# Two attention layers: the batch loop written out, the first stack loads issued after the row maxima, and in the first layer the mask added by TensorE, maxima taken over blocks and rows normalised by ScalarE

### Which function is being tuned?

```python
q, k, v = split(x @ w_qkv.T + b_qkv)            # 16 heads of 16
q, k = rope(q), rope(k)
scores = einsum('bhqd,bhkd->bhqk', q, k) * scale
scores = where(tril, scores, finfo.min)
ex = exp(scores - max(scores, -1))
o = einsum('bhqk,bhkd->bhqd', ex / (sum(ex, -1) + 1e-08), v)
x = layernorm(x + o @ w_out.T + b_out)          # layer 1
x = layernorm(x + mixture_of_experts(x))        # layer 2, top 4 of 16
x = layernorm(x + attention(x))                 # layer 3, one key and value head, no mask
x = layernorm(x + sorted_glu(x))                # layer 4, top 1 of 8
```

### What was edited?

In both layers `over_batches` goes, and every engine's body is written out for each batch from -2 to 16, so that semaphore waits have constants. The first of four groups of stack loads moves from slot 4 to slot 5 of the SyncE queue, behind that slot's row maxima, and the waits for the DRAM copies go with it.

In the first layer the mask becomes 128 x 128 (bfloat16), and TensorE adds it to the diagonal block of each score tile by a matmul with a 128 x 128 identity. VectorE's four fused instructions per head become three plain maximum reductions: one over the three blocks of query blocks 0 and 1, which gives three maxima, and one each for query blocks 2 and 3; one small operation per four heads puts the blocks' maxima together. VectorE's normalisation of the output rows becomes a ScalarE activation with scale and bias in slots 13 and 14; the bias is made by one more small operation on VectorE and one on GpSimd.

```diff
-                mm = pe.matmul(m_ps[...], qs[...], kr, start=True, stop=True)
+                mm = pe.matmul(m_ps[:, m_bank(part), col:col + w], qs[0:MAX_ROW, hm, qb * P:(qb + 1) * P],
+                               kr, start=True, stop=not causal)
+                if causal:
+                    mm = pe.matmul(m_ps[:, m_bank(part), col + qb * P:col + w], ident16[:], mask[:],
+                                   start=False, stop=True)
...
-                over_batches(pe, body, -2, (2, 14), NB)
+                for b in range(-2, NB + 1):
+                    body(b)
...
+                        if causal and s in (13, 14) and exists(b - 1):
+                            i = s - 13
+                            act.wait_ge(rstd_made, 2 * ((b - 1) * 2 + i + 1))
+                            at(act, stored, (b - 1) * DMA)
+                            for n in (2 * i, 2 * i + 1):
+                                ins = act.activation(yo[:, n, :], hb[:, i, n - 2 * i, :], ACT.Identity,
+                                                     bias=offset[:, n:n + 1], scale=rstd[:, n:n + 1])
+                            ins.then_inc(y_normed, 1)
...
-                    def normalise(i):
-                        dve.wait_ge(rstd_made, (b - 1) * 2 + i + 1)
-                        at(dve, stored, (b - 1) * DMA)
-                        for t in range(2):
-                            n = 2 * i + t
-                            ins = dve.tensor_scalar(yo[:, n, :], hb[:, i, t, :], mv[:, n, 0:1], rstd[:, n:n + 1],
-                                                    ALU.subtract, ALU.mult)
-                        ins.then_inc(y_normed, 1)
...
-                                if causal:
-                                    ins = dve.tensor_tensor_reduce(junk[:, S * part + first:S * part + first + w], scores,
-                                                                   mask[:, S - w:S], 1.0, MASKED, ALU.add, ALU.max, col)
-                                else:
-                                    ins = dve.tensor_reduce(col, scores, AX.X, ALU.max)
+                                if not causal:
+                                    dve.wait_ge(m_scored, n + 1)
+                                    dve.tensor_reduce(col, m_ps[:, m_bank(part), :], AX.X, ALU.max).then_inc(m_reduced, 1)
+                                elif qb == 1:
+                                    dve.wait_ge(m_scored, n + 1)
+                                    scores = m_ps[:, m_bank(part), 0:3 * P].rearrange("p (i k) -> p i k", k=P)
+                                    dve.tensor_reduce(blocks[:, hm, :], scores, AX.X, ALU.max).then_inc(m_reduced, 1)
+                                elif qb >= 2:
+                                    if qb == 3 and hm % GH == GH - 1:
+                                        dve.wait_ge(m_reduced, n - 1)
+                                        four = blocks[:, hm - GH + 1:hm + 1, :]
+                                        dve.tensor_tensor(mx[...][:, :, 0:2],
+                                                          four[:, :, 0:2], spread(four, [[3, GH], [2, 2]]), ALU.max)
+                                    dve.wait_ge(m_scored, n + 1)
+                                    dve.tensor_reduce(col, m_ps[:, m_bank(part), 0:(qb + 1) * P], AX.X, ALU.max).then_inc(m_reduced, 1)
...
-                            sp.wait_ge(q_written, (b + 2) * DMA)
-                        if s in (4, 7, 11, 15) and exists(b + 1):
-                            gt = (4, 7, 11, 15).index(s)
+                        if s in (5, 7, 11, 15) and exists(b + 1):
+                            gt = (5, 7, 11, 15).index(s)
+                            if gt == 0:
+                                sp.wait_ge(q_written, (b + 2) * DMA)
+                                if causal:
+                                    sp.wait_ge(k_written, (b + 2) * DMA)
```

More of the change, by code:

```diff
@@ L73, in then @@
             self.eng.wait_ge(self.sem, self.n)
[L76 to L92, removed]
 def exists(b):
@@ L247, in attention_layer @@
             cs = sb("cos_sin", [P, 2, S])
-            mask = sb("causal_mask", [P, S], BF16)
-            junk = sb("junk", [P, NM * S], BF16)
+            mask = sb("causal_mask", [P, P], BF16)
+            ident16 = sb("identity_16", [P, P], BF16)
+            blocks = sb("block_max", [P, H, 3])
+            minus_mean = sb("minus_mean", [P, 4])
+            offset = sb("offset", [P, 4])
         def psum(n, banks):
@@ L333, in row_scores @@
                                 mm = pe.matmul(m_ps[:, m_bank(part), col:col + w], qs[0:MAX_ROW, hm, qb * P:(qb + 1) * P],
-                                               kr, start=True, stop=True)
+                                               kr, start=True, stop=not causal)
+                                if causal:
+                                    mm = pe.matmul(m_ps[:, m_bank(part), col + qb * P:col + w], ident16[:], mask[:],
+                                                   start=False, stop=True)
                                 if last_of_part[qb]:
@@ L526, in body @@
                             act.activation(dst, x0_ps[0:n, 0, :], ACT.Identity, bias=bqk[0:n, i:i + 1]).then_inc(qk_evac, 1)
-                over_batches(act, body, -2, (2, 14), NB)
+                for b in range(-2, NB + 1):
+                    body(b)
             @block.vector
@@ L626, in other_work @@
                                 chain.then(dve.bn_aggr(mv[:, 2 * i + 1, :], stats[:, 2 * i + 1, :]))
+                                if causal:
+                                    dve.tensor_scalar(minus_mean[:, 2 * i:2 * i + 2],
+                                                      mv[:, 2 * i:2 * i + 2, 0:1].rearrange("p t e -> p (t e)"),
+                                                      -1.0, None, ALU.mult)
                                 dve.tensor_scalar(veps[:, 2 * i:2 * i + 2],
@@ L629, in other_work @@
                                                   LN_EPS, None, ALU.add).then_inc(var_made, 1)
-                        if causal and qb == 3 and s in (13, 14) and exists(b - 1):
-                            normalise(s - 13)
                     if isinstance(b, int) and b == -2:
@@ L648, in body @@
                                 n = (bm * H + hm) * NM + part
-                                if causal:
-                                    if first == 0:
-                                        at(dve, m_reduced, n - NM + 1)
-                                        at_alone(dve, m_scored, n + 1, dve_passed)
-                                else:
-                                    dve.wait_ge(m_scored, n + 1)
-                                w = (qb + 1) * P if causal else S
-                                col = mx[:, hm * TB + qb:hm * TB + qb + 1]
@@ L658, in body @@
-                                scores = m_ps[:, m_bank(part), first:first + w]
-                                if causal:
-                                    ins = dve.tensor_tensor_reduce(junk[:, S * part + first:S * part + first + w], scores,
-                                                                   mask[:, S - w:S], 1.0, MASKED, ALU.add, ALU.max, col)
-                                else:
-                                    ins = dve.tensor_reduce(col, scores, AX.X, ALU.max)
-                                if last_of_part[qb]:
-                                    ins.then_inc(m_reduced, 1)
@@ L667, in _ @@
-                chain.per_two = 2 * (GROUPS * (3 if causal else 2) + 2 * 2)
-                over_batches(dve, body, -2, (2, 14), NB, chain)
+                                col = mx[:, hm * TB + qb:hm * TB + qb + 1]
+                                if not causal:
+                                    dve.wait_ge(m_scored, n + 1)
+                                    dve.tensor_reduce(col, m_ps[:, m_bank(part), :], AX.X, ALU.max).then_inc(m_reduced, 1)
[7 more added lines that the diff above has]
+                                        four = blocks[:, hm - GH + 1:hm + 1, :]
+                                        dve.tensor_tensor(mx[:, (hm - GH + 1) * TB:(hm + 1) * TB].rearrange("p (h q) -> p h q", q=TB)[:, :, 0:2],
+                                                          four[:, :, 0:2], spread(four, [[3, GH], [2, 2]]), ALU.max)
+                                    dve.wait_ge(m_scored, n + 1)
+                                    dve.tensor_reduce(col, m_ps[:, m_bank(part), 0:(qb + 1) * P], AX.X, ALU.max).then_inc(m_reduced, 1)
@@ L676, in _ @@
                 if causal:
+                    pool.memset(ident16[:], 1.0)
                     pool.memset(mask[:], 0.0).then_inc(const_made, 1)
                     pool.wait_ge(const_made, 2)
-                    pool.affine_select(out=mask[:], in_=mask[:], pattern=[[-1, S]], compare_op=ALU.is_ge,
-                                       fill=MASKED, base=384, channel_multiplier=1)
+                    pool.affine_select(out=mask[:], in_=mask[:], pattern=[[-1, P]], compare_op=ALU.is_ge,
```

(16 more changed lines are left out.)

### Where does the old version spend its time?

How to read it: one execution, slowest core, us unless ns; L and a number is a source line. 1 busy time by engine, 2 the same in 40 slices (tenths; PEclk the granted TensorE clock), 3 DMA queues, 4 the chain that set the end, 5 groups by cost and what they waited for, 6 DMA issues and landing times. The chain is left out here.

```text
span 3713.5 us, 68083 instructions
## 1 busy us (share of the span) xinstructions
PE 2963.6 (80%) x18456; PEld 2134.6 (57%) x18456; DVE 2288.4 (62%) x6534; ACT 1813.0 (49%) x3390; POOL 1550.7 (42%) x1687
## 2 busy tenths in 40 slices
PE   5888888888876566299999418999999999996575
PEld 3656555565655455199999404555555555555575
DVE  4677777777754344344444456877777777774466
ACT  2555455555543222166666434665665666662154
POOL 5454545454426666388788530011110110113556
PEclk8999999999887777599999758999999999996588
DMA  4655465646524545488888873222232232213432
GB/s 101 112 112 110 92 126 98 125 90 127 91 74 161 176 165 173 128 141 144 142 142 145 200 243 67 69 64 53 62 76 53 58 79 53 58 48 115 152 105 86
DMA packets 297202, 410.13 MB, mean 110 GB/s; under 512 B 37534, under 2 KB 243871, under 8 KB 287648
## 3 DMA queue, kind: packets, MB, share of 16 engines
q1 hardware_dynamic: 238880, 317.43, 35.3%
q0 software_dynamic: 57984, 88.91, 11.9%
HBM read 214.31 MB, written 189.27 MB: 109 GB/s over the span
## 5 line engine op out<-in xcount | busy, mean ns | idle before, releaser
L479 ACT ACTIVATE l_probs<-l_ps_exp 128x512 f32<-128x512 f32 (+1 forms) x1792 | 959.6, 568 | 745.8 <-PE l_ps_exp L353 728.5
L333 PE MATMUL l_ps_max<-l_k_stack,l_q_stack 126*128 126x512 f32 (+3 forms) x2048 | 762.5, 408 | 108.0 <-DVE l_row_max L660 72.5
L663 DVE TENSOR_REDUCE l_row_max<-l_ps_max 128x1 f32<-128x512 f32 x1024 | 683.1, 687 | 247.4 <-PE l_ps_max L333 214.2
L353 PE MATMUL l_ps_exp<-l_q_stack,l_k_stack 128*128 128x512 f32 (+3 forms) x2048 | 710.9, 390 | 56.9 <-DMA l_q_stack<-l_max_parts 41.8
L333 PEld LDWEIGHTS l_ps_max<-l_k_stack,l_q_stack 126*128 126x128 f32 x2048 | 386.5, 199 | 455.2 <-DVE l_row_max L663 261.0
L660 DVE CUSTOM_DVE_ANT_0 l_junk<-l_ps_max,l_causal_mask 128x128 bf16<-128x128 f32 (+3 forms) x1024 | 459.4, 483 | 251.4 <-PE l_ps_max L333 237.0
L353 PEld LDWEIGHTS l_ps_exp<-l_q_stack,l_k_stack 128*128 128x128 f32 x2048 | 405.0, 198 | 266.4 <-ACT l_probs L479 101.5
L377 PE MATMUL l_ps_o<-l_probs,l_v_ones 128*32 128x512 f32 (+3 forms) x4096 | 496.1, 558 | 15.6 <-ACT l_o_raw L471 12.1
L697 POOL TENSOR_SCALAR_AFFINE_SELECT l_probs<-l_probs 128x384 f32<-128x384 f32 (+1 forms) x512 | 204.4, 422 | 408.0 <-ACT l_probs L479 407.6
L724 POOL TENSOR_TENSOR l_x_residual<-l_x_residual,l_b_out 128x1024 f32<-128x1024 f32 x32 | 76.4, 2387 | 678.8 <-DMA l_x_residual<-x 678.8
L1734 POOL DMA_INDIRECT e_sorted_rows<-e_x_rows,e_positions x256 | 266.8, 1042 | 168.2 <-issue 143.2
(11 more groups left out here) (306 smaller groups left out, 6647.1 us busy)
## 6 DMA issues: line engine op xcount, KB each, us to landing
l_q_stack<-l_q_stacked SPq DMA_DIRECT2D x384, 128.0 KB, 3.9
e_x_tile<-e_sorted_rows SPq DMA_DIRECT2D x272, 138.0 KB
l_q_stacked<-l_q_parts SPq DMA_DIRECT2D x32, 1024.0 KB, 5.3
l_k_stack<-l_k_stacked SPq DMA_DIRECT2D x192, 128.0 KB, 6.0
l_x_to_turn<-x SPq DMA_DIRECT2D x32, 512.0 KB, 5.1
l_k_stacked<-l_k_parts SPq DMA_DIRECT2D x16, 1024.0 KB, 4.5
l_x_residual<-x SPq DMA_DIRECT2D x32, 512.0 KB, 4.5
x<-l_y_out SPq DMA_DIRECT2D x32, 512.0 KB, 4.7
```

Source lines behind the costliest of these rows:

```text
L333: mm = pe.matmul(m_ps[:, m_bank(part), col:col + w], qs[0:MAX_ROW, hm, qb * P:(qb + 1) * P], kr, start=True, stop=True)
L353: mm = pe.matmul(e_ps[:, e_bank(s, bk), col:col + w], kr, qs[:, s, q0:S], start=True, stop=True)
L479: act.activation(probs[:, g % 2, j, c * S:c * S + width[c]], e_ps[:, e_bank(s, c), 0:width[c]], ACT.Exp, scale=SCALE).then_inc(e_exped, 1)
L663: ins = dve.tensor_reduce(col, scores, AX.X, ALU.max)
```

### How long did it take before?

| | before |
|---|---|
| median of 3 runs | 3716.87 us (3714.18 to 3719.0) |
| profiled execution | 3715.23 us, span 3713.5 us |
| TensorE matmul busy | 2963.6 us (80%) |
| VectorE busy | 2288.4 us (62%) |
| ScalarE busy | 1813.0 us (49%) |
| GpSimd busy | 1550.7 us (42%) |
| mean granted TensorE clock | 0.882 |

### What was predicted before the run?

TensorE was taken to set the first attention layer's pace, stopped in turn by VectorE, ScalarE and a transfer. 3,717 - 88 (net batch gains) - 31 (loops) = 3,598 us; predicted 3,600 us, range 3,510 to 3,665.

### What happened to the run time?

Change in run time: -1.5%.

The changed kernel took 3661.53 us (median of 4 runs, 3657.24 to 3671.12); the kernel before took 3715.52 us beside it. The ratio is 0.9854, with a 95% interval of 0.983 to 0.9879: 54 us less, where 117 us less were forecast. The time lies inside the stated range, near its upper end.

What follows compares the result with a forecast made beforehand.

Steps and rivals of the forecast that it cites:

- the step that failed: First layer: TensorE's weight loads wait 8 us per batch for VectorE; most of that wait was expected to go.
- The step before it: First layer: VectorE sheds some 11 us of 64 per batch, 7.5 us by shorter maxima and 3.3 us by moved normalisation.
- The masks: First layer: 64 mask matmuls per batch on TensorE cost 5 us, a bit over a quarter of 18 us unpipelined.
- The feared 18 us: First layer, the other side: masks don't pipeline, cost 18 us per batch, total about 3,809 us; chance of slower 0.06.
- The stack loads: First layer: maxima queued ahead of the first stack loads, so the transfer's wait of 2.5 us per batch goes.
- The loops: Both layers: written-out loops remove six return stalls of 2.6 us in each layer, 31 us in all.
- The number of batches: First layer: the net gain of 5.5 us per batch was counted for 16 batches, 88 us in all.

### Why the forecast had the direction right and the size wrong

**The main cause.** The change saved 54 us of 3716 (ratio 0.9854), where 117 us were forecast. In the first layer a batch took 60.8 us in place of 63.9: TensorE stood still 4.9 us less per batch (3.5 in place of 8.4 us), but its matmuls, with the masks now among them, were busy 1.8 us more. About two thirds of the 54 us came from the change's smallest parts: with only the loops written out and the first stack loads behind the maxima the kernel stood at 0.9902, 36 us less (29 to 45 by the interval). All the computing in the first layer that was moved between engines took the batch period from 62.4 us (with those two parts alone) to 60.8 us. The lighter VectorE freed 4.3 us per batch, as the kernel showed when the mask matmuls were left out (58.1 us), and the mask matmuls took 2.7 us of it back.

These are the windows from 300 to 900 us (stretch, length; busy time of TensorE, its weight loads, VectorE, ScalarE and GpSimd, with instructions; granted clock, DMA share, GB/s) of five kernels, in the order of the table below:

```profile
300.00:900.00 600.00, 521.50 (x3423) 353.96 (x3421) 440.22 (x1638) 312.22 (x581) 300.71 (x444) 0.93 0.55 106
300.00:900.00 600.00, 521.50 (x3504) 360.21 (x3503) 449.49 (x1680) 318.73 (x598) 310.69 (x457) 0.96 0.57 111
300.00:900.00 600.00, 541.70 (x3569) 370.30 (x3568) 428.27 (x1689) 342.55 (x647) 311.37 (x483) 0.93 0.58 113
300.00:900.00 600.00, 543.40 (x3760) 379.01 (x3759) 438.62 (x996) 362.19 (x685) 337.51 (x515) 0.97 0.61 118
300.00:900.00 600.00, 565.73 (x4228) 377.24 (x4230) 415.57 (x954) 347.18 (x653) 316.96 (x486) 0.99 0.59 115
```

Each busy time, times the period over 600 us, gives the time per batch. The ends of matmuls are modelled, so TensorE's two columns are estimates.

| kernel | period us | TensorE busy | TensorE still | VectorE busy |
|---|---|---|---|---|
| before | 63.9 | 55.5 | 8.4 | 46.9 |
| loops and stack order changed | 62.4 | 54.2 | 8.2 | 46.7 |
| and rows normalised by ScalarE | 61.4 | 55.4 | 6.0 | 43.8 |
| and new maxima, without masks | 58.1 | 52.6 | 5.5 | 42.4 |
| and masks: the change | 60.8 | 57.3 | 3.5 | 42.1 |

**VectorE's waits: the step that failed.** The prediction took 8 us per batch from the row that says how long the weight loads of the maximum pass waited for VectorE, 75.6 us in a stretch of 600 us with 9.4 batches, and 2.5 us more from the 23.3 us that the exponential pass waited for a transfer. Together that is 98.9 us, but in the whole stretch TensorE's matmuls stood still for only 78.5 us (600 less 521.5). A part of the weight loads' wait lay beside matmuls that were still running, and could not be won. The row of the matmul queue for the same wait has 47.8 us, 5.1 us per batch. With the lighter VectorE and no masks 11.5 us of it was left, 1.1 us per batch. So most of the wait went, as forecast, but that was 4.0 us and not 8.

Nor was all of that won. A wait for GpSimd came up in its place (18.7 us in 600 us, 1.8 us per batch), and TensorE stood still only 2.7 us less per batch. The rest of the 4.3 us is matmul time: the same matmuls were busy 1.6 us less per batch. The granted clock, 0.97 against 0.96, accounts for a part of that; the remainder stays open. That 4.0 and 4.3 us are so close is chance.

**VectorE's work.** The step before it failed too. The prediction had VectorE shed some 11 us per batch, 7.5 us of them by the new maxima. VectorE's busy time fell by 4.8 us: 2.9 us with the normalisation and 1.8 us with the new maxima. The prediction added up durations that overlap. In the timeline of the kernel before, an accumulator read starts together with the next pass where one follows at once, so its 80 ns take no time of their own (start us, us):

```profile
600.25 0.08 DVE L660 DVE_READ_ACCUMULATOR2_ANT l_row_max<- 128x1 f32 x1
600.25 0.55 DVE L660 CUSTOM_DVE_ANT_0 l_junk<-l_ps_max,l_causal_mask 128x384 bf16<-128x384 f32 x1
600.73 0.08 DVE L660 DVE_READ_ACCUMULATOR2_ANT l_row_max<- 128x1 f32 x1
600.73 0.69 DVE L660 CUSTOM_DVE_ANT_0 l_junk<-l_ps_max,l_causal_mask 128x512 bf16<-128x512 f32 x1
```

Even so the new maxima without masks gave 3.4 us per batch (61.4 to 58.1 us). Of these 2.9 us are shorter matmul time, with a granted clock of 0.97 in place of 0.93, and only 0.5 us less standing still. Why the clock stood higher there, no run separates.

**The masks.** Put at 5 us per batch, they cost 2.7 us when taken out. As matmul time the 5 us was about right: TensorE's busy time per batch is 57.3 us with the masks and 52.6 us without, 4.7 us more. What failed was to count that in full beside the waits. Without the masks TensorE stood still 5.5 us per batch and with them 3.5: some of their time fills waits for GpSimd's masking of the probabilities and for the key stack. The granted clock also differed, 0.99 in that stretch with the masks and 0.97 without. The feared 18 us did not come: in the timeline a mask matmul started and the next matmul 40 to 50 ns after it, though its own row says 232 ns.

```profile
420.38 0.23 PE L320 MATMUL l_ps_max<-l_causal_mask,l_identity 128*128 128x128 bf16 x1
420.43 0.36 PE L317 MATMUL l_ps_max<-l_k_stack,l_q_stack 126*128 126x256 f32 x1
420.63 0.23 PE L320 MATMUL l_ps_max<-l_causal_mask,l_identity 128*128 128x128 bf16 x1
420.67 0.48 PE L340 MATMUL l_ps_exp<-l_q_stack,l_k_stack 128*128 128x512 f32 x1
```

That is the timeline of the changed kernel (start us, duration us).

**The stack loads.** The prediction counted the whole wait for the row maxima's transfer, 2.5 us per batch. The wait went, but the stack loads that now come second made TensorE wait 11.7 us in 600 us for the key stack. The order gave 1.0 us per batch with the old work on VectorE, and 1.2 us with the new.

**The loops.** Put at 15 us in each layer, from stops of ScalarE of 2.6 us at each return in the second layer. There the period fell by 1.2 us over the twelve looped batches, some 14 us: right. In the first layer it fell by 0.5 us, hardly more than the 0.4 us by which profiles of nearly the same work differ, and that layer ended 7 us sooner. The stops were much the same there, as the prediction took them to be. These are ScalarE's and VectorE's stops in the kernel before between 300 and 900 us, and TensorE's between 2200 and 3200 us, in the second layer (total, times, longest us):

```profile
ACT l_o_raw L471 <- issue: 14.5, 5, 3.2
DVE l_junk L660 <- issue: 11.4, 5, 2.7
PE l_ps_exp L353 <- issue: 6.8, 2, 3.7
```

With the loops written out all three rows are gone. In the first layer TensorE's own queue had no such row, so a stop of ScalarE is not yet one of TensorE. As a total the loops alone gave some 12 us (6 to 18 by the interval), where 31 us were forecast.

**The number of batches.** The sum multiplied by 16. But the first batch starts only after its loads and projections, and the last ones run without a batch ahead of them, and the change gained nothing there: the first residual load was issued at 158.2 us before and 161.3 us after, and the last at 1058.6 and 1020.5 us, 41 us between them over 13 full periods and a tail. By those rows a gain of 3.1 us counts some 13 times.

Put together per batch of the first layer: forecast -8, +5, -2.5 and -0.9 for loops, -6.4 us; measured -4.3, +2.7, -1.0 and -0.5, -3.1 us. The kinds of gain and cost were there, but nearly every term came out about twice too large. The errors have both signs: with the masks put at the measured 2.7 us and all else as it was, the sum would have been another 37 us off. So that the time still fell inside the stated range is in part luck.

**What the sum left out.** That the parts depend on each other, so that another order of adding them would share the gain out differently. The new maxima with the normalisation left on VectorE made the batch slower, 63.3 us in place of 62.4 us; the normalisation moved alone gave 1.0 us, and with the new maxima 2.5 us. While VectorE normalises it overlaps GpSimd's products, and equal operations took from 392 to 1370 ns, and TensorE, which now has the masks to do as well, waited 25.0 us in 600 us for VectorE, against 9.7 us with the normalisation on ScalarE.

### What carries over to other kernels?

Price a stop of an engine by the row of the queue that stands still, not by that of the loads that run ahead of it. Check that the waits you mean to win don't add up to more than the engine stood still, and that the durations you add don't overlap. Expect a part of any wait that is taken away to come back as the next one in the queue. An order of transfers is a trade: look for the first user of the one that is now second. Before moving work from one engine to another that is nearly full, test the cheap parts alone; here loops and transfer order gave about two thirds of the gain.

### What did the hardware show that was not expected?

TensorE's granted clock was 0.93 on average between 300 and 900 us before and 0.99 after. In the kernel before it fell after a stop, as these windows show (stretch in us, its length, TensorE's busy time, granted clock, DMA share, GB/s):

```profile
540.00:544.00 4.00, 3.34 (x28) 1.00 1.02 119
544.00:548.00 4.00, 1.42 (x9) 1.00 1.13 205
548.00:552.00 4.00, 4.00 (x21) 0.58 1.06 125
552.00:556.00 4.00, 3.53 (x30) 1.00 0.03 2
```

In the second window TensorE was busy for 1.42 us of 4; it waited 3.1 us there for the row maxima's transfer. In the third, when it had work again, it ran mostly at the lower of its two levels, 1.2 GHz, and in the fourth at 2.4 GHz. The Trainium skill describes this in "TensorE: Matmul & The Clock Gate", section "HAM oscillation — how this bites in real kernels": a wait for a transfer lets the clock fall, and the next piece of work starts at half rate. The windows agree. Over the stretch from 300 to 900 us the clock stood at 0.98 or 0.99 in all three kernels that have the mask matmuls, and at 0.93 to 0.97 in the five others. In the three TensorE also stood still less, 3.5 to 4.5 us per batch against 5.5 to 8.4 us. That the masks keep the clock up by filling waits fits these numbers, but no run separates it.
